# A two-layer graph network: feature operands of 128 rows, and node ids made relative one item ahead

## The diff under test

The feature tile and the feature part of the weight go from 64 rows to 128, with rows 64 to 127 zeroed once, so the f32 product of the record stage has 128 rows. The count of filled groups is no longer raised to at least 1, so an empty item issues no gather and no scatter, and the loads of the record stage wait for the records and ids of the item that had the buffer. In the sum stage the ids of item k + 1 are made relative before the one-hots of item k.

```diff
@@ setup_stage, sync and vector
-                           (g.wmr[:, 0:D], wm[0:D, :]), (g.wm2[:, :], wm[D:D + FE, :]), ...
+                           (g.wmr[:, 0:D], wm[0:D, :]), (g.wm2[0:FE, :], wm[D:D + FE, :]), ...
+            nc.vector.memset(g.wm2[FE:P, :], 0.0)
             dve.wait_ge(s_hc, groups)
...
                     link(nc.vector.tensor_scalar(g.filled[:, :], g.filled[:, :], P.bit_length() - 1, None, ALU.arith_shift_right))
-                    link(nc.vector.tensor_scalar(g.filled[:, :], g.filled[:, :], 1, None, ALU.max))
@@ record_stage
-        feat = sb("feat", [FE, SLOTS, IT])
+        feat = sb("feat", [P, SLOTS, IT])
...
                 if again:
+                    sp.wait_ge(s_src, k - SLOTS + 1)
+                    sp.wait_ge(s_rec, k - SLOTS + 1)
+                    sp.sem_inc(s_free, 1)
                     sp.wait_ge(scattered[s], moved)
...
-                sp.dma_start(feat[:, s, :], feat_h[:, bass.ds(e0, IT)]).then_inc(edge_in[s], 16)
+                sp.dma_start(feat[0:FE, s, :], feat_h[:, bass.ds(e0, IT)]).then_inc(edge_in[s], 16)
...
+            pe.wait_ge(s_blank, 1)
             skewed(pe, step)
...
+            nc.vector.memset(feat[FE:P, :, :], 0.0).then_inc(s_blank, 1)
             skewed(dve, step)
@@ sum_stage, vector
+            def within(i, c):
+                k = i * SLOTS + c
+                s = c % SLOTS
+                dve.wait_ge(rec_in[s], after(i, c, 16))
+                at_least(dve, s_hot_b, k - DEPTH + 1)
+                at_least(dve, s_apart, k - DEPTH + 1)
+                nc.vector.tensor_scalar(rel[:, c % DEPTH, :], rec[:, s, :, RW - 1], g.b128[:, SRC, bass.ds(k, 1)], None, ALU.subtract).then_inc(s_rel, 1)
+
             def step(i, c):
                 k = i * SLOTS + c
-                u, v, s = c % DEPTH, (c - 2) % DEPTH, c % SLOTS
-                if item(i, c):
-                    dve.wait_ge(rec_in[s], after(i, c, 16))
-                    at_least(dve, s_sum, k - DEPTH + 1)
-                    at_least(dve, s_apart, k - DEPTH + 1)
-                    nc.vector.tensor_scalar(rel[:, u, :], rec[:, s, :, RW - 1], g.b128[:, SRC, bass.ds(k, 1)], None, ALU.subtract).then_inc(s_rel, 1)
+                u, v = c % DEPTH, (c - 2) % DEPTH
+                if isinstance(k, int) and k == 0:
+                    within(i, c)
+                if item(i, c + 1):
+                    within(i, c + 1)
                 b = bass.ds(dve.value_load(g.bt[0:1, SRC, bass.ds(k - 2, 1)], min_val=0, max_val=NB), 1) if item(i, c - 2) else None
                 if item(i, c):
                     dve.wait_ge(s_rel, k + 1)
+                    at_least(dve, s_sum, k - DEPTH + 1)
                     for j in range(EARLY, CH):
@@ gnn_two_layers
-        g.wm2 = sb("wm2", [FE, D])
+        g.wm2 = sb("wm2", [P, D])
```

More of the change, by code:

```diff
@@ L174, in _ @@
                            (g.x[:, :, :], xn.rearrange("(b p) d -> p b d", p=P)),
-                           (g.wmr[:, 0:D], wm[0:D, :]), (g.wm2[:, :], wm[D:D + FE, :]), (g.wmr[:, D:2 * D], wr),
+                           (g.wmr[:, 0:D], wm[0:D, :]), (g.wm2[0:FE, :], wm[D:D + FE, :]), (g.wmr[:, D:2 * D], wr),
                            (g.brow[:, 0, :], bm), (g.brow[:, 1, :], br)):
@@ L776, in record_stage @@
         (s_rel, s_src, s_far, s_out_of, s_shift, s_blk, s_of, s_ranked, s_place, s_base, s_mine, s_pos, s_to,
-         s_apart, s_hot_t, s_got, s_rec, s_pass) = (
+         s_apart, s_hot_t, s_got, s_rec, s_pass, s_blank, s_free) = (
             sem(f"rc_{n}") for n in ("rel", "src", "far", "outside", "shifted", "blk", "of", "ranked", "place", "base", "mine",
-                                     "pos", "to", "apart", "hot_t", "got", "rec", "pass"))
+                                     "pos", "to", "apart", "hot_t", "got", "rec", "pass", "blank", "free"))
         block = ctx.enter_context(nc.Block())
```

## The program it belongs to

```python
def layer0(x, src, dst, W, a_left, a_right):        # attention over the edges of each dst node
    h = x @ W.T
    e = leaky_relu((h @ a_left.T)[src] + (h @ a_right.T)[dst], 0.2)[:, 0]
    ex = exp(e - segment_max(e, dst)[dst])
    alpha = ex / segment_sum(ex, dst)[dst]
    return segment_sum(h[src] * alpha[:, None], dst)

def layer1(x, row, col, edge_attr, edge_t, Wm, bm, Wr, br):
    msg = concatenate([x[col], edge_attr, edge_t], axis=1)     # 128 + 32 + 32
    agg = segment_sum(msg, row)
    return 0.5 * (agg @ Wm + bm) + (x @ Wr + br)

x = layernorm(x + layer0(x, src, dst, ...))          # x: 6250 x 128, 206250 edges sorted by dst
x = layernorm(x + layer1(x, src, dst, ...))          # row = src, col = dst
```

## Where the time went without the edit

| what | value |
|---|---|
| time, median of 3 runs | 5450.16 us (5449.05 to 5451.04) |
| the profiled execution: its own time, its span | 5450.1 us, 5448.3 us |
| PE busy | 4429.7 us (81%) |
| DVE busy | 2914.6 us (53%) |
| ACT busy | 2719.0 us (50%) |
| POOL busy | 3219.4 us (59%) |
| indirect gathers of the first layer (L434), scatters of the record stage (L812) | 1653 each |

### Profiler output for the unedited kernel

One profiled execution on the slowest core, in us unless ns is written; L12 is line 12 of the kernel. 1 busy time (PEld: TensorE's weight loads), 2 busy tenths in 40 slices (PEclk: granted clock), 3 DMA queues, 4 the chain that ended last, 5 costly groups with the idle time before them and its releaser, 6 DMA issues. The chain is left out here.

```text
span 5448.3 us, 148027 instructions
## 1 busy us (share of the span) xinstructions
PE 4429.7 (81%) x31167; PEld 3421.4 (63%) x31168; DVE 2914.6 (53%) x14511; ACT 2719.0 (50%) x6664; POOL 3219.4 (59%) x3336
## 2 busy tenths in 40 slices
PE   1377766766666676669999999999999999978886
PEld 1366666666656666656666666666666666666665
DVE  6666666666666666753333333333333333355556
ACT  4366555555555655643333333333333333378787
POOL 0477777777777777526676676676676666500000
PEclk6566676666677666765555555555555555599998
DMA  3133333333333333215555555555555555467776
GB/s 89 32 55 55 54 54 55 55 54 55 55 55 55 55 55 55 42 41 122 122 122 124 121 122 122 122 124 123 123 124 121 122 123 121 105 169 191 191 191 162
DMA packets 767395, 536.51 MB, mean 98 GB/s; under 512 B 554525, under 2 KB 567780, under 8 KB 767040
## 3 DMA queue, kind: packets, MB, share of 16 engines
q1 hardware_dynamic: 661376, 316.99, 29.8%
q0 software_dynamic: 105792, 217.53, 15.6%
HBM read 420.90 MB, written 116.00 MB: 99 GB/s over the span
## 5 line engine op out<-in xcount | busy, mean ns | idle before, releaser
L812 POOL DMA_INDIRECT records<-rec,to x1653 | 1610.0, 974 | 772.9 <-issue 764.6
L434 POOL DMA_INDIRECT rows<-node_table,meta x1653 | 1583.2, 958 | 535.5 <-issue 477.7
L866 PE MATMUL ps_g<-wm,feat 64*128 64x128 f32 x3624 | 1439.1, 499 | 0.0
L866 PEld LDWEIGHTS ps_g<-wm,feat 64*128 64x128 f32 x3624 | 906.6, 310 | 354.7 <-issue 354.7
L834 ACT ACTIVATE rec<-ps_g 128x512 f32<-128x512 f32 x453 | 270.5, 597 | 1511.1 <-PE ps_g L866 1511.1
L889 DVE TENSOR_TENSOR place<-ps_p,base 128x200 f32<-128x200 f32 x453 | 166.2, 367 | 1437.7 <-PE ps_p L857 1393.9
L865 PE MATMUL ps_g<-first,hot_t 128*128 x5436 | 909.1, 306 | 0.0
L517 PE MATMUL ps_o<-rows,wgt 128*128 128x130 f32 x3624 | 798.6, 388 | 69.7 <-DVE wgt L608 65.6
L499 PE MATMUL ps_x<-identb,rows 128*128 128x128 bf16 x3624 | 404.4, 280 | 538.9 <-DMA rows<-node_table,meta 524.5
L517 PEld LDWEIGHTS ps_o<-rows,wgt 128*128 128x128 f32 x3624 | 685.9, 282 | 85.6 <-DVE wgt L608 80.1
L499 PEld LDWEIGHTS ps_x<-identb,rows 128*128 128x128 bf16 x3624 | 306.3, 127 | 622.7 <-DMA rows<-node_table,meta 606.1
(11 more groups left out here) (177 smaller groups left out, 5611.6 us busy)
## 6 DMA issues: line engine op xcount, KB each, us to landing
rec<-records SPq DMA_DIRECT2D x453, 258.0 KB, 3.0
dsts<-dst_h SPq DMA_DIRECT2D x453, 256.0 KB
feat<-feat_h SPq DMA_DIRECT2D x453, 128.0 KB
rows<-node_table,meta POOLq DMA_INDIRECT x1653
records<-rec,to POOLq DMA_INDIRECT x1653
meta<-meta_h SPq DMA_DIRECT2D x907, 4.0 KB
node_table<-second SPq DMA_DIRECT2D x1, 3275.0 KB, 23.4
xt_sb<-xt SPq DMA_DIRECT2D x1, 3200.0 KB
```

The lines of the kernel that those rows point to most:

```text
L434: pool.indirect_dma_start(out=rows[:, s, j, :], out_offset=None, in_=g.table_d, in_offset=bass.IndirectOffsetOnAxis(ap=meta[:, s, j, 0:1], ...
L812: pool.indirect_dma_start(out=g.rec_d, out_offset=bass.IndirectOffsetOnAxis(ap=to[:, s, j:j + 1], axis=0), in_=rec[:, s, j, :], in_offset= ...
L866: mm = nc.tensor.matmul(to_j, feat[:, s, j * P:(j + 1) * P], g.wm2[:, :], start=False, stop=True)
```

## Timing with the edit

Faster: a run takes 3.2% less time than it did.

The kernel after takes 5272.2 us (median of 4 runs, 5267.71 to 5281.53) against 5449.6 us before (median of 4 runs, the 3 of the table above and one more): a ratio of 0.9676, with a 95% interval of 0.966 to 0.9693. The profiled execution took 5267.84 us, with a span of 5265.9 us.

The account below looks back on a forecast made before the run. With TensorE's row-change gaps gone, GpSimd's scatters were to pace the record stage, and VectorE's sequencer the sum stage: 5450 - 210 (record stage) + 12 (sum stage) = 5252 us, range 5200 to 5315.

Parts of the forecast that it names:

- The idle 0.2 us around each 64-row product: Record stage, TensorE: gaps of 0.22 and 0.19 us a group come from going 128 rows to 64 and back, and go.
- The strongest rival: Record stage: gaps belong to 32-bit/16-bit operand changes, TensorE keeps 5.22 us, sum stage pays its wait: 5465 us; slower 0.03.
- A group then takes 0.75 us: Record stage, TensorE: without gaps a group falls from 1.16 to 0.75 us, an item to about 3.6 us.
- GpSimd then sets the pace: Record stage: 1653 indirect DMAs at 1.28 us, 2116 us, against TensorE's 2365 us; the stage gains about 210 us.
- The 40 us given back: Record stage: allowance for trailing empty items that keep TensorE's and VectorE's work, and for filling the stage.
- The range's upper end: Whole kernel: 5315 us, said to hold a GpSimd that takes 1.31 us for each scatter.
- Waits and dropped scatters of empty items: Zero rows, the loads' added waits and the first layer's skipped gathers lie off the path; trailing empty items lose one scatter.
- VectorE's sequencer is the limit: Sum stage: 0.48 us idle after rel is sequencer work, not the wait for rel; otherwise 60 us would be gained.
- The added wait: Sum stage: the new order's one more wait costs 0.02 to 0.04 us over 453 items, 10 to 15 us slower.

## Review

### Why the prediction was nearly right, and which term it mis-sized

The forecast was 5252 us (5200 to 5315), and 5272.2 us was measured. The main cause is that the feature product no longer changes TensorE's row count, which had idled its weight loader for 0.19 to 0.22 us at each of 8 changes an item. With the rows changed alone the kernel took 5243.62 us against 5451.75 us before, 208 us less, more than the whole change brings; the new order of the sum stage then lost about 30 us of it.

**The idle 0.2 us around each 64-row product are the price of the change of row count.** This was right. With 64-row products, put together in each item so that the count changes 2 times instead of 8, the item fell from 5.22 to 4.00 us. That is 5.22 less six times 0.2 us. The Trainium skill says in TensorEngine Tiling (Array Packing), section Key Properties, that changing the tiling mode drains TensorE: "Mode switching requires drain". If a 64-row product runs in a tiling mode of its own, which no run here shows, the trace agrees, with 0.19 to 0.22 us idle at each change at 1.2 GHz. The strongest rival, that the gaps belong to the change between 32-bit and 16-bit operands, is ruled out for the most part: in the kernel after these still alternate, there is no gap, and 0.31 of the 0.41 us of a group came back.

**A group then takes 0.75 us.** Slightly off: it takes 0.85 us at 1.2 GHz where f32 and bf16 products alternate at 128 rows, and the item 3.96 us instead of the 3.6 forecast. With the 64-row products put together a group has 0.75 us, drains not counted. So 0.10 us a group stays in the kernel after; whether it belongs to the change of type wasn't tried. It cost nothing, since TensorE was no longer the limit.

**GpSimd then sets the pace, at 1.28 us a scatter.** Right: 1.284 us, and it never waits longer than the 0.3 us between any two. The record stage fell by 217.7 us, where 210 were forecast. The 40 us given back for filling and for the empty items at the end were well sized, though no row stood behind them: 5 us passed from the first product to the first scatter (2414.5 to 2419.5) and 37 us from the last scatter to the last copy (4523.5 to 4561.0). The range's upper end was not what its reason gives: 1653 scatters at 1.31 instead of 1.28 us are 50 us more, 5302 us and not 5315. The clock rose from a mean of 0.50 to 0.77 and gave nothing: with the 64-row products put together it stayed at 0.50, and the kernel took 5246 us. Waits and dropped scatters of empty items were to lie off the path; with the whole change except the sum stage's the kernel took 5241.51 us, as with the rows alone.

**In the sum stage VectorE's sequencer is the limit, not the wait for rel.** Right, and shown three ways. The one-hots no longer depend on the rel before them and still came 0.59 us behind it in the mean, against 0.53 before. Leaving out the register load of the block number, so that every item is added into block 0, takes no operation off any engine; it took 77 us off the kernel with the new order, and 48 us off the one with the old order (5241.51 to 5193.26 us). And without that register load the one-hots of the old order followed their rel by 0.03 us. The kernel before shows that last point too, at the start of the sum stage: the first two items have no block number to load yet, and the third is the first that has. I could have read it there (timeline, the first item and the third):

```profile
4787.26 0.23 DVE L1005 TENSOR_SCALAR rel<-rec,b 128x4 f32<-128x4 f32 x1 [11.52 <-DMA rec<-records]
...
4787.53 0.48 DVE L1010 TENSOR_SCALAR hot<-iota,rel 128x128 f32<-128x128 f32 x2
...
4789.98 0.23 DVE L1005 TENSOR_SCALAR rel<-rec,b 128x4 f32<-128x4 f32 x1 [0.76 <-DMA rec<-records]
...
4790.65 0.48 DVE L1010 TENSOR_SCALAR hot<-iota,rel 128x128 f32<-128x128 f32 x2 [0.44 <-DVE rel L1005]
```

The first item's one-hots follow their rel by 0.04 us, the third's by 0.44 us, though its rel too had waited for a load. So it is the register load between the two that counts, and a wait ahead of rel doesn't hide it.

**The added wait costs 0.02 to 0.04 us an item, 10 to 15 us.** This is the term that was mis-sized. The sum stage became 28.4 us longer, 0.063 us an item. With the sum stage in its old order and one more wait, for a value reached long before, the kernel took 5272.63 us against 5241.51 without: 31 us, 0.07 us an item. So the price is that of the wait itself, the new order shows none of its own, and the estimate of half of it or less had no row behind it. Together with the 6.7 us longer turn to the sum stage, of which the forecast had nothing, and less the 8 us that the record stage gave beyond the forecast, it makes 15 us (16.4 + 6.7 - 7.7), which is the profiled execution's 5267.84 us against 5252; the median of the runs lies another 4 us higher. Of the 6.7 us of the turn, 6.1 lie in a DRAIN of GpSimd's queue at the end of the record stage, which took 8.4 us instead of 2.3. It is as long in all five kernels in which empty items issue no scatter and the loads have the added waits, and 2.3 us in the three without these two steps; which of them lengthens it, and why, stays open.

### What to carry to other kernels

An engine that the profile shows as busy all the time can lose a good part of it, here 1.22 of 5.22 us that came back when the products were only reordered: look at the gaps of its weight loads, and keep the row count of neighbouring products the same, by zero rows or by putting the products of one kind together. Before an operation is moved ahead to hide a wait, look for items whose program has less register work between the two operations (here the first two of the stage, ahead of the first register load): if the dependent operation follows at once there, the idle time in the loop is the sequencer's. What shortened it here was a register load less, and a wait more lengthened it. The releaser that a profile names is the last event before, and need not be the reason.

### What the runs showed of the hardware

- A change between 64-row and 128-row products idles the weight loader for 0.19 to 0.22 us at 1.2 GHz. Going between f32 and bf16 at the same row count shows no such gap, though a group takes 0.85 us there against 0.75 with products of one kind together, drains not counted.
- The row count of a product itself costs nothing to speak of: a 64-row f32 pair is shown with 0.79 us before, a 128-row one with 0.74 after, both at 1.2 GHz. The Trainium skill says of weight loads, in TensorE: Matmul & The Clock Gate, Part 2, that their time goes by the columns and that the row count doesn't matter. The rows come near it: the pair's two loads are shown with 0.50 us at 64 rows and 0.55 at 128.
- A VectorE wait against a register's value that is long since met costs 0.07 us in a loop that the sequencer limits.
- With a register load between them, VectorE's second operation came 0.44 us behind the one that it depends on, and without it 0.03 to 0.04 us.
- A DRAIN of GpSimd's queue at the end of a stage took 8.4 us in the five kernels whose last, empty items issue no scatter, and 2.3 us in the three in which they do. They differ in the loads' added waits too, so the cause isn't shown.
- PE's granted clock stayed at 0.50 over a stretch in which PE was shown busy 84% of the time (1505.55 of 1800 us, 64-row products put together), and had a mean of 0.77 in one with 66% (1182.51 of 1800 us, 128 rows). The stretch with more busy time had the lower clock; why wasn't tried.
